# Two-layer conditioned attention kernel: another order of the work between self-attention and cross-attention

## The diff under test

ScalarE copies X3T before it copies the source's transpose, and TensorE turns X3 inside the self-attention, after the last `values` and ahead of the last `turn_values`. Gate-up unit 0 stands ahead of O's turn. Unit 1 is split: steps 0 and 1 ahead of the output projection, steps 2 and 3 behind it. Unit 2 stays ahead of the queries, units 3 and 4 behind them, as before.

```diff
@@ ScalarE, self_attention
                     if tail:
                         third_norm(b)
                     values_out(n, 0, 3)
+                    if tail:
+                        third_T(b)
                     source_T(n + 1)
@@ ScalarE, between_attentions
                     b = n - 1
-                    if tail:
-                        third_T(b)
                     attended_T(n, 0, 4)
@@ TensorE, self_attention, fill
+                        if where == "last values" and tail:
+                            turn(5, X3, X3T_ps, ready=(X3_ok, b))
@@ TensorE, between_attentions
                     b = n - 1
+                    pe.wait_ge(kv_ok, at(n, 2, 2))
                     if tail:
-                        turn(5, X3, X3T_ps, ready=(X3_ok, b))
+                        pe.wait_ge(fold_ok, 2)
+                        gate_up(b, 0, GU_BANKS[0])
                     pe.wait_ge(O_ok, at(n, NG, 4))
                     turn(4, O, OT_ps)
                     if not tail:
                         keep_clock(0, 1)
-                    pe.wait_ge(kv_ok, at(n, 2, 2))
                     if tail:
-                        pe.wait_ge(fold_ok, 2)
-                        gate_up(b, 0, GU_BANKS[0])
+                        gate_up(b, 1, GU_BANKS[1], steps=(0, 1))
                     pe.wait_ge(OT_ok, at(n, 2, 1))
                     for tt in range(NT):
                         project(OUT_BANKS[tt], 0, tt, OT, w_out, 0, L).then_inc(att_ps, 1)
                     if not tail:
                         keep_clock(0, 1)
                     if tail:
-                        gate_up(b, 1, GU_BANKS[1])
+                        gate_up(b, 1, GU_BANKS[1], steps=(2, 3))
                     turn(5, tok1, tok1T_ps, ready=(tok1_ok, n))
```

## The computation

```python
x = rmsnorm(tokens, attn_norm_w) * (1 + 0.1 * tanh(scale)) + shift
q, k, v = rope(heads(x @ qkv_w.T + qkv_b))             # 16 heads of 16
tokens = tokens + merge_heads(masked_attn(q, k, v)) @ out_w.T + out_b
query = rmsnorm(tokens, sq_norm_w); src = rmsnorm(seq_tokens, s_norm_w)
cq = query @ wq.T + bq; ck = src @ wk.T + bk; cv = src @ wv.T + bv
update = (merge_heads(masked_attn(cq, ck, cv)) @ mha_out_w.T + mha_out_b) * valid_rows
tokens = tokens + sigmoid(concat(tokens, update) @ gate_w.T + gate_b) * update
h = rmsnorm(tokens, ffn_norm_w)
g, val = split(h @ gu_w.T + gu_b)                      # hidden size 1024
return tokens + silu(g) * val @ down_w.T + down_b
```

## Where the time went without the edit

| | |
|---|---|
| time, median of 3 runs | 1633.89 us (1633.72 to 1635.48) |
| the profiled execution: its own time | 1632.55 us |
| its span | 1630.6 us |
| granted TensorE clock, mean | 0.997 |
| PE busy | 1556.0 us, 95% |
| DVE busy | 1192.0 us, 73% |
| ACT busy | 849.9 us, 52% |
| POOL busy | 285.7 us, 18% |
| OT copy (L1108), PE idle until it | 0.9 us, 3 times |
| X3T copy (L1150), PE idle until it | 1.6 us, 2 times |

### Its profile

One profiled execution on the slowest core, in us unless ns is written; L12 is line 12 of the kernel. 1 busy time (PEld: TensorE's weight loads), 2 busy tenths in 40 slices (PEclk: granted clock), 3 DMA queues, 4 the chain that ended last, 5 costly groups with the idle time before them and its releaser, 6 DMA issues.

```text
span 1630.6 us, 34224 instructions
## 1 busy us (share of the span) xinstructions
PE 1556.0 (95%) x12266; PEld 1103.6 (68%) x12266; DVE 1192.0 (73%) x2881; ACT 849.9 (52%) x1597; POOL 285.7 (18%) x463
## 2 busy tenths in 40 slices
PE   7999998999999999999999999999999999999988
PEld 6677766566666666666666666666666666666666
DVE  6799977777676767676767677767676777767653
ACT  5788863445454545454545454545445454545452
POOL 4677842101010101010101010101010000001010
PEclk9999999999999999999999999999999999999999
DMA  8344432201010101010101010101010101010100
GB/s 274 144 191 182 191 157 97 63 16 45 24 46 23 45 13 54 10 58 10 58 10 51 16 51 16 51 14 54 6 61 6 61 6 61 6 61 6 61 1 13
DMA packets 39714, 94.35 MB, mean 58 GB/s; under 512 B 4928, under 2 KB 20704, under 8 KB 39424
## 3 DMA queue, kind: packets, MB, share of 16 engines
q1 hardware_dynamic: 37152, 86.59, 15.4%
q0 software_dynamic: 2176, 7.22, 1.2%
q10 hardware_dynamic: 352, 0.09, 0.0%
HBM read 56.14 MB, written 37.75 MB: 58 GB/s over the span
## 4 chain that ended last, share of the span: by engine, by line
PE 69%; ACT 10%; DVE 4%; issue 2%; ACTq 0%; POOL 0%; DVEq 0%; POOLq 0%
PE bank L1299 17%; PE bank L1374 14%; PE bank L1279 13%; ACT Pt L1097 8%; PE bank L1385 6%; PE bank L1294 4%; PE bank L1393 4%; PE bank L1363 2%; PE bank L1322 2%; PE bank L1354 2%; PE bank L1288 2%; PE bank L1272 2%; ACT QKT L1085 1%; DVE dead L1677 1%; ACT th L1157 0%
## 5 line engine op out<-in xcount | busy, mean ns | idle before, releaser
L1097 ACT ACTIVATE Pt<-bank 128x1024 f32<-128x1024 f32 x256 | 262.0, 1024 | 229.4 <-PE bank L1299 229.4
L1299 PE MATMUL bank<-QKT 32*128 32x256 f32 x2048 | 289.9, 400 | 20.8 <-ACT Pt L1097 1.6
L1294 PE MATMUL bank<-QKT 32*128 32x256 f32 x2048 | 269.8, 400 | 2.5 <-ACT QKT L1085 2.5
L1299 PEld LDWEIGHTS bank<-QKT 32*128 32x128 f32 x2048 | 175.3, 184 | 141.9 <-ACT Pt L1097 66.8
L1374 PE MATMUL bank<-X3T,w_gu 128*128 128x256 f32 x1024 | 251.2, 384 | 0.7 <-ACT X3T L1150 0.7
L1374 PEld LDWEIGHTS bank<-X3T,w_gu 128*128 128x128 f32 x1024 | 186.4, 191 | 28.1 <-DVE VP L1743 4.6
L1767 DVE TENSOR_REDUCE QS<-bank 128x4 f32<-128x1024 f32 x128 | 155.2, 1223 | 52.5 <-PE bank L1294 50.9
L1767 DVE TENSOR_REDUCE QX<-bank 128x4 f32<-128x1024 f32 x128 | 153.8, 1221 | 47.6 <-PE bank L1294 46.8
L1011 POOL TENSOR_TENSOR rstd<-mse,mhalf 128x1 f32<-128x1 f32 x32 | 18.9, 606 | 906.9 <-DVE mse L1830 906.9
L1294 PEld LDWEIGHTS bank<-QKT 32*128 32x128 f32 x2048 | 165.1, 184 | 16.8 <-issue 10.4
L1090 ACT ACTIVATE QKT<-bank 128x256 f32<-128x256 f32 x128 | 49.1, 384 | 238.6 <-PE bank L1322 238.6
(11 more groups left out here) (272 smaller groups left out, 2750.1 us busy)
## 6 DMA issues: line engine op xcount, KB each, us to landing
o<-stored SPq DMA_DIRECT2D x68, 512.0 KB, 3.3
stored<-o SPq DMA_DIRECT2D x64, 512.0 KB, 2.6
src<-in_fside SPq DMA_DIRECT2D x17, 256.0 KB, 2.7
X<-in_x SPq DMA_DIRECT2D x16, 256.0 KB, 6.3
out_dram<-res SPq DMA_DIRECT2D x15, 256.0 KB, 2.2
qrow<-in_cond SPq DMA_DIRECT2D x17, 128.0 KB, 3.4
w_gu<-in_gu_wT POOLq DMA_DIRECT2D x1, 2048.0 KB, 12.9
w_down<-in_down_wT POOLq DMA_DIRECT2D x1, 1024.0 KB, 14.3
```

The lines of the kernel that those rows point to most:

```text
L1097: nc.scalar.activation(Pt[:, g % 2, 2 * pair:2 * pair + 2].rearrange("p j t c -> p (j t c)"), psum[:, 4 * 512:6 * 512], ACT.Exp).then_inc( ...
L1294: return nc.tensor.matmul(ps[j][:, qt * C:(qt + 1) * C], QKT[j * HP:(j + 1) * HP, g, qt * P:(qt + 1) * P], QKT[j * HP:(j + 1) * HP, g, C:2 ...
L1299: return nc.tensor.matmul(ps[4 + j % 2][:, kt * C:(kt + 1) * C], QKT[j * HP:(j + 1) * HP, g, C + kt * P:C + (kt + 1) * P], QKT[j * HP:(j + ...
```

## Forecast, written ahead of the run

The prediction took VectorE's chain behind the output projection to hold each border's end, so TensorE's gain went unpaid: -0.06 to +0.1 us per border, -1 to +1.5 us over 15, giving 1633.5 us, range 1629.0 to 1637.5 us.

## On the chip

The edit cost 0.61% of the run time.

| | before | after |
|---|---|---|
| median of 5 runs each, us | 1633.89 (1632.3 to 1635.48) | 1642.68 (1642.33 to 1648.85) |
| span of the profiled execution, us | 1630.6 | 1640.4 |
| PE busy, us | 1556.0 | 1562.0 |
| DVE busy, us | 1192.0 | 1191.8 |
| ACT busy, us | 849.9 | 849.1 |

The ratio is 1.0061, 95% interval 1.0044 to 1.0078: slower by 8.79 us, outside the range of the prediction. DVE and ACT do the same work in the same time.

What follows compares the result with a forecast made beforehand.

Steps and rivals of the forecast that it cites:

- TensorE's two holes are filled: At the border: X3's turn fills the 0.49 us idle before the last turn of values, unit 0 the 0.25 us before O's turn.
- TensorE reaches its end of the border 0.6 to 0.7 us earlier: TensorE, up to the end of gate-up unit 4: 0.6 to 0.7 us gained per border, about 10 us over 15 borders.
- That lead is not paid out, because th of unit 4 also waits for VectorE's hid of unit 2: Behind unit 4: ScalarE's th also needs VectorE's hid, which ends at 891.10 us, only 0.06 us before TensorE's end.
- The projection does not come earlier, and ends where it did, at about 882.13 us: Output projection at the border: summed to end at about 882.13 us, against just before 882.11 us in the kernel before.
- the X3T wait: TensorE's new wait for the X3T copy ahead of unit 0, taken as about 0.2 us.
- Sum per border between -0.06 and +0.1 us: Net effect at each border, making -1 to +1.5 us over 15 borders: no change, chance 0.70.
- The strongest way to slower: X3T or OT copy late, projection and VectorE's chain 0.4 us later per border, 6 us in all, 1640 us; slower 0.13.

## Afterwards

### Why the prediction was wrong

The kernel takes 1642.68 us where it took 1633.89 us, ratio 1.0061 (1.0044 to 1.0078); forecast was no change, 1633.5 us, 1629.0 to 1637.5 us. The main cause: gate-up unit 0 now stands ahead of O's turn, so O is turned 1.55 us later and the output projection, which needs O's copy, starts 0.52 us later (5.54 instead of 5.02 us behind the start of the row's last `values`, the point from which every place in a border is counted below). Before, unit 0 stood behind O's turn and its 1.80 us hid the 1.30 us from that turn over ScalarE's copy to the projection; now the two stand one behind the other. VectorE's chain starts with that projection, has at most 0.06 us of slack, and hands the delay on, grown to 0.61 us at the tok1 add, to ScalarE's th of unit 4 and the cross-attention: 0.61 us at each of 15 borders, 9.1 us.

- **TensorE's two holes are filled.** Right. The idle of 0.49 us ahead of the last turn of values and of 0.25 us ahead of O's turn are gone.
- **TensorE reaches its end of the border 0.6 to 0.7 us earlier.** Wrong in size: it was 0.25 us (unit 4 ends at 15.73 instead of 15.98 us). The terms named, holes of 0.49 and 0.25 us less a wait of 0.2 us, give only 0.54 us in the first place. The new wait for the X3T copy is 0.44 us, and the projection is lengthened by 0.09 us behind the OT copy, which leaves about 0.2 us.
- **That lead is not paid out, because th of unit 4 also waits for VectorE's hid of unit 2.** Right, and it is the mechanism of the loss as well. With VectorE's add of BP, which stands in that chain, done on 16 of 256 columns only (0.19 instead of 0.69 us), the changed kernel fell to 1633.45 us, while the same cut left the kernel before at 1633.59 us. So before the change TensorE and VectorE ended the border level, and after it VectorE alone set the end.
- **The projection does not come earlier, and ends where it did, at about 882.13 us.** This is the step that failed. That is 6.97 us behind the start of the last values, and the second tok1 add came at 7.56 us, 0.59 us later. The sum added the X3T wait, unit 0, O's turn, half a unit and the projection, the right five pieces in the right order, but three of them were too short: the X3T wait by 0.23 us, unit 0 by 0.08 us (1.81 us up to O's turn, not 1.73), and the projection by 0.25 us, since it was booked at the 1.73 us by which eight of its matmuls put off what follows and not the 1.98 us to the end of the last result. The step from there to VectorE, 0.04 us, was left out, and O's turn was 0.01 us too long. Together 0.59 us. The sum was then compared with a measured start of VectorE (882.11 us), in which 0.27 us of the shortfall are contained, since they are there in the kernel before too: unit 0 (1.80 us there), the end of the last result (0.16 us) and the step to VectorE (0.04 us). The other 0.32 us are the longer wait and the projection's 0.09 us. So nearly half of the shortfall comes from setting a sum of shortest pieces against a measured time.
- **Sum per border between -0.06 and +0.1 us.** It followed from the failed step; measured 0.61 us. The rest of the argument, that a delay of the projection is paid one for one, held: with nothing but half a unit moved ahead of the projection the kernel before took 1647.95 us, the projection 0.87 us later and th of unit 4 0.86 us later.
- **The strongest way to slower: X3T or OT copy late, the projection 0.4 us later, 1640 us.** This is what happened, with 0.52 us at the projection and 0.61 us at the border's end. It had been given a chance of 0.13 and deserved far more, since only 0.06 us of slack stood against it. The late X3T copy comes from X3's turn: it ended at 1.66 us, and ScalarE, done with its Oh copy at 1.50 us, waited 0.18 us for it. The OT copy ended 0.07 us ahead of the projection.

The parts one by one: the early turn and copy of X3 alone made 1632.76 us, ratio 0.9995 (0.9986 to 1.0005), neither gain nor loss, because the hole it filled came back as a longer wait for O (0.78 us). The split around the projection does no harm and no good: without it the changed kernel took 1643.44 us, TensorE waited 0.69 us for the OT copy in the place of the half unit and ended its work of the border 0.87 us later, level with VectorE's chain. With only half of unit 0 ahead of O's turn, the other half behind it and unit 1 whole behind the projection, the projection came at 4.68 us and the kernel took 1630.68 us, ratio 0.9981 (0.9972 to 0.999), though the wait for the X3T copy was as long. That leaves unit 0's whole length ahead of O's turn as the part that costs.

The Trainium skill, in Perfetto Trace Analysis, section Optimization Strategies, advises to keep the matmul engine as busy as possible and, where it idles, to speed up the engines that block the critical path. The traces bear out the second half: in the changed kernel 0.50 us less of VectorE's work took 0.51 us off each border. They put a limit to the first: with TensorE's two idle stretches filled and its work at the border ended 0.25 us earlier, the kernel was 8.79 us slower.

The spans of the two profiled executions differ by 9.8 us. The 15 borders make 9.1 us of it. The last row adds 1.0 us, where TensorE's granted clock fell further (below), and the first of the 15 borders came 0.33 us earlier in the changed kernel (its last `values` started at 375.35 instead of 375.68 us): 9.1 + 1.0 - 0.3 = 9.8 us.

### What to carry to other kernels

Where two engines hand work to and fro, what sets the next stage is when the first link of the other engine's chain is issued, not how full the fuller engine is; filling work belongs behind the turn whose copy takes time, as much of it as covers the time from the turn to the matmul that needs the copy (here 1.30 us: the turn and half a unit of 0.87 us), and only what is beyond that goes ahead of the turn (here the other half of unit 0, which filled the wait for O and more). Before a stretch is called free, sum it to the end of the last result that the other engine waits for, not to the start of the next matmul, compare sums only with sums made of the same pieces, and give every new wait the latency of its whole path (here 1.30 us from O's turn to the projection, 1.43 us from X3's turn to unit 0). Where two chains end level, a gain in one alone is worth nothing (0.50 us of VectorE's work cut in the kernel before: 0.01 us) and a loss in either is paid in full, so an uncertain sum should lean to slower.

### What the runs showed of the hardware

A turn of four 128x128 blocks, ScalarE's copy of the 128x512 result and the start of the matmul that needs it took 1.29 to 1.30 us from turn to matmul, and the same in three kernels, whether TensorE waited or did half a unit in between (882.69 to 883.99, 881.51 to 882.80, 876.86 to 878.16 us). Where a half unit of 0.87 us filled it there was no idle left, and still the projection's eight matmuls behind it took 1.98 us, 0.09 us more than in the kernel before (1.89 us), where the copy had ended 1.04 us ahead of them. Unit 0 shows the same: 1.81 us up to the next turn where it started 0.14 us behind the X3T copy, and 1.73 us with the early turn alone, where the copy had ended 0.95 us ahead.

TensorE idles 2.8 us in the last row, ahead of X3's turn, in both kernels. Behind it the granted clock fell, by different amounts. Each row below gives a stretch and its length in us, the busy us of PE, PEld (TensorE's weight loads), DVE, ACT and POOL, the granted clock, the DMA share and GB/s. Before:

```profile
1604.00:1612.00 8.00, 7.34 (x26) 6.19 (x27) 1.82 (x4) 2.45 (x6) 0.18 (x1) 0.79 0.05 16
```

After:

```profile
1613.00:1621.00 8.00, 7.31 (x24) 6.03 (x24) 1.16 (x3) 2.27 (x5) 0.00 (x0) 0.65 0.02 8
```

The granted clock is 0.79 and 0.65 there. Such a mean means that part of it ran at the lower level of 1.2 GHz and the rest at 2.4 GHz. The three gate-up units behind the turn took 7.13 us before and 7.87 us after, the turn itself 0.96 and 1.22 us: 1.0 us of the spans' difference. The change has no part in it by its code. The traces of the other six kernels show the same units at 7.13 us twice, 7.53, 7.66, 7.90 and 8.44 us. The 7.66 us are those of the kernel before with VectorE's add cut, whose TensorE program is that of the kernel before to the letter (7.13 us), so the length goes with the execution and not with the order of the matmuls.
